# A fused attention kernel: the next batch's x normalized by ScalarE from the table of scales instead of by GpSimd from a copy

## The chip, the core and the metric

The kernel is one program on one core of a Trainium2 chip. A core has five engines that run side by side, each with its own queue of instructions in program order: TensorE (PE; PEld is its weight load), VectorE (DVE), ScalarE (ACT), GpSimd (POOL) and SyncE (SP), which here only issues transfers. They wait for each other through semaphores. The metric is the device time of one execution in microseconds (us). A change of less than 1% of it cannot be told from none here.

## The reference

Four layers work on x, 16 batches of 512 rows of 512 numbers, float32. The change touches the first one and its overlap with the second:

```
x = x + tanh(g_xattn[0]) * attention(layernorm(x), ctx, Wq, bq, Wkv, bkv, Wo, bo)   # 16 heads of 32, 120 keys
x = x + tanh(g_ffn[0])   * routed(layernorm(x), Wg, bg, We, be)                     # gate, argmax of 8 experts, relu(x @ We[e] + be[e])
x = x + tanh(g_xattn[1]) * attention(layernorm(x), ctx, ctx, Wq, bq)                # one head
x = x + tanh(g_ffn[1])   * ternary_linear(layernorm(x), weight, bias)               # quantized input and weight

layernorm(x) = (x - mean(x)) / sqrt(var(x) + 1e-5)       # over the 512 numbers of a row
```

With `istd = 1 / sqrt(var + eps)` and `offset = -mean * istd`, the layernorm of a row is `x * istd + offset`: one multiplication and one addition with two numbers of that row.

## The kernel before

The phases follow each other with barriers between: `prepare` (weights, keys and values, and the pairs istd and offset of every row of the first x, kept in SBUF as the table `x_scales`, 64 tiles by 2), `attend_and_route` (first attention, and the gate of the expert layer), the experts, the second attention, the quantized layer. The change is in `attend_and_route`.

A batch is four tiles of 128 rows (TILES is 4). One iteration b of that phase does the rest of the attention of batch b, the gate of batch b - 1 (route), and the normalizing, turning and first queries of batch b + 1 (prefetch). Iterations 0, 1 and 2 are written out, 3 to 14 run in a loop of two at a time, 15 and 16 are written out and have no prefetch; iteration 0 has no route. Each engine has its own `iteration` function; the order of the calls in it is the order of that engine's queue, written by hand.

The names that matter, with the engine and the line:

- SP, `load_x` L545: the 1 MB load of batch b + 1 into one half of `attend_x`, issued once all four sums of batch b - 1 were added (`sum_done`).
- DVE, `keep_scales` L861: copies the four pairs of a batch out of the table into the small tile `attend_scales`. For batch 0 it stands behind the scaling of the row bo (L942), and that waits until three rows have been loaded (`rows_loaded`).
- POOL, `normalize` L1034: four instructions, one per tile, `attend_x` times scale plus offset into `attend_xn`. It waits for `x_loaded`, for the copied scales, and until the previous batch's tiles have been turned (`x_hi`). Behind it `add_bias` L1041: four additions of the row bo to `attend_x` in place; each waits for the normalized tile. Both stand at the head of POOL's iteration; behind them `normalize_routed` (L1047 to L1056) and `scatter` L1064, which writes the rows of batch b - 1 to their experts by four indirect transfers.
- PE, `turn` L579: four transposes of a tile into one of the two banks of `attend_turns`; the same function turns `attend_xn` and the gate's tiles. It waits until the use of its bank two uses before was emptied (`turn_done`). The order of uses in an iteration is: gate tile 0, gate tile 1, weigh 0, gate tile 2, gate tile 3, weigh 1, x tiles 0 to 3, weigh 2, weigh 3, ranks, counts. So the turn of gate tile 3 waits until weigh 0 has been emptied, by `out_lo` (DVE L837).
- ACT in an iteration: `routed_hi` 0, `query_hi` 2, `routed_hi` 1, `out_hi` 0 (L747), `weights_of` 1 (L740: four exponentials, each with a read of its sum behind it), `gate_mass` 0 (L753, waits for DVE's `gate_best` 0), `query_hi` 3 (L734), `routed_hi` 2 and 3, `out_hi` 1, then batch b + 1's `x_hi` (L722).
- DVE around there: `gate_best` 0, `share_values` 1 (L851 and L854: the product of `attend_v` and `attend_share`, both in SBUF), `query_lo` 3 (L830, waits for `query_hi` 3), `out_lo` 0 (L837), `routed_lo` 2 (L816).

Of the kernel before, what the change touches and what calls it, by code (L numbers as in the profile page):

```python
# [61 lines left out]
def wait_apart(eng, sem, n, passed):  # L62


    wait(eng, sem, n)
    if not isinstance(n, int):
        eng.sem_inc(passed, 1)
# [375 lines left out]
def attend_and_route(nc, hold, t, consts, keep):  # L443


    with ExitStack() as ctx:
# [1 line left out]
        wq, wo, wg = hold["wq"], hold["wo"], hold["wg"]  # L448
        bq_cols, bo_row, bg_row = mem.sbuf("bq_cols", [P, CHUNKS]), mem.sbuf("bo_row", [P, D]), mem.sbuf("bg_row", [P, D])
        x = mem.sbuf("x", [P, 2, TILES, D])  # L450
        scales = mem.sbuf("scales", [P, TILES, 2])
        half = mem.sbuf("half", [P, TILES])
        xn = mem.sbuf("xn", [P, TILES, D])
        x_t = [mem.sbuf(f"x_t_{h}", [P, CHUNKS, SEQ], F32R) for h in ("hi", "lo")]
# [24 lines left out]
        turns = mem.psum("turns", [P, 2, CHUNKS, P])  # L479

        S = {n: mem.sem(n) for n in (
            "rows_loaded", "row_scaled", "x_loaded", "k_loaded0", "k_loaded1", "v_loaded", "filled", "scales_kept", "xn_ready",
            "x_biased", "sum_ready", "sum_done", "turn_ready", "turn_done", "x_hi", "q_hi", "scored", "shifted", "weighed", "inverted", "v_ready", "out_hi",
            "stats1_made", "moments1_made", "spread1_made", "mean1_turned", "istd1_made", "offset1_made",
            "xn1_ready", "x1_hi", "best_made", "best_turned", "best_found", "massed", "expert_read",
# [231 lines left out]
        @block.scalar  # L717
        def _(act):
            def turned_hi(use, out, done):
                n, bank = use  # L720
                act.wait_ge(S["turn_ready"], n + 1)
                act.activation(out, turns[:, bank], ACT.Copy).then_inc(S[done], 1)  # L722

            def x_hi(uses, i):
                turned_hi(uses["x", i], x_t[0][:, :, i * P:(i + 1) * P], "x_hi")

            def routed_hi(uses, i):
                turned_hi(uses["routed", i], x1_t[0][:, i % 2], "x1_hi")

            def query_hi(uses, b, m):  # L730
                n, bank = uses["query", m]
                act.wait_ge(S["sum_ready"], n + 1)
                wait(act, S["scored"], GROUPS * b + m - 1)
                act.activation(q[0][:, m % 2, :], sums[:, bank, :], ACT.Identity,  # L734
                               bias=bq_cols[:, m:m + 1]).then_inc(S["q_hi"], 1)

            def weights_of(b, m):
                act.wait_ge(S["shifted"], GROUPS * b + m + 1)
                for g in range(GROUP):
                    act.activation(weights[0:KEYS, m % 2, g, :], score[0:KEYS, g, :], ACT.Exp,  # L740
                                   bias=shift[0:KEYS, m % 2, g:g + 1],
                                   accum_out=total[0:KEYS, m % 2, g:g + 1]).then_inc(S["weighed"], 1)

            def out_hi(uses, m):
                n, bank = uses["weigh", m]
                act.wait_ge(S["turn_ready"], n + 1)
                act.activation(out_t[0][:, m, :], turns[:, bank].rearrange("p c n -> p (c n)"), ACT.Copy  # L747
                               ).then_inc(S["out_hi"], 1)

            def gate_mass(b, i):  # L750
                act.wait_ge(S["best_turned"], TILES * b + i + 1)
                act.wait_ge(S["best_found"], TILES * b + i + 1)
                act.activation(logits[:, i % 2, :], logits[:, i % 2, :], ACT.Exp, bias=minus_best[:, i:i + 1],  # L753
                               accum_out=mass[:, i:i + 1]).then_inc(S["massed"], 1)

            act.wait_ge(S["rows_loaded"], 16 * 3)
            for i in range(TILES):
                x_hi(FIRST_TURNS, i)
            for m in range(2):
                query_hi(FIRST_SUMS, 0, m)  # L760

            weights_of(0, 0)

            def iteration(b, odd, s, r, route, attend, prefetch):
                p = b - 1
                if route:
                    routed_hi(r, 0)
                if attend:
                    query_hi(s, b, 2)
                if route:  # L770
                    routed_hi(r, 1)
                if attend:
                    out_hi(r, 0)
                    weights_of(b, 1)
                if route:
                    gate_mass(p, 0)
                if attend:
                    query_hi(s, b, 3)
                if route:
                    routed_hi(r, 2)  # L780
                    routed_hi(r, 3)
                if attend:
                    out_hi(r, 1)
                if prefetch:
                    x_hi(r, 0)
                if attend:
                    weights_of(b, 2)
                if prefetch:
                    for i in range(1, TILES):
                        x_hi(r, i)  # L790
                if attend:
                    out_hi(r, 2)
                if route:
                    gate_mass(p, 1)
                if attend:
                    weights_of(b, 3)
                if prefetch:
                    query_hi(s, b + 1, 0)
                if route:
                    gate_mass(p, 2)  # L800
                if attend:
                    out_hi(r, 3)
                if prefetch:
                    query_hi(s, b + 1, 1)
                    weights_of(b + 1, 0)
                if route:
                    gate_mass(p, 3)

            iterations(act, iteration)

        @block.vector
        def _(dve):
# [42 lines left out]
                                  share[0:KEYS, m % 2, :].unsqueeze(2).broadcast_to([KEYS, GROUP, HEAD]), ALU.mult  # L855
                                  ).then_inc(S["v_ready"], 1)

            def keep_scales(b):

                wait_apart(dve, S["xn_ready"], TILES * b, passed)  # L860
                dve.tensor_copy(scales[:], keep["x_scales"][:, bass.ds(TILES * b, TILES), :]).then_inc(S["scales_kept"], 1)  # L861

            def gate_logits(uses, b, i):
                n, bank = uses["gate", i]
                dve.wait_ge(S["sum_ready"], n + 1)
# [74 lines left out]
            dve.wait_ge(S["counted"], 1)  # L940
            dve.wait_ge(S["rows_loaded"], 16 * 3)
            dve.tensor_scalar(bo_row[:], bo_row[:], consts["gates"][:, 0:1], None, ALU.mult).then_inc(S["row_scaled"], 1)  # L942
            keep_scales(0)
            for i in range(TILES):
                x_lo(FIRST_TURNS, 0, i)
            for m in range(2):
# [5 lines left out]
            def iteration(b, odd, s, r, route, attend, prefetch):  # L952
                p, logits_at = b - 1, {}
                if route:
                    routed_lo(r, p, 0)
                if prefetch:
                    keep_scales(b + 1)
                if attend:
                    peaks(b, 1)
                if route:  # L960
# [63 lines left out]
        def _(pool):  # L1024
            pool.memset(half[:], -0.5).then_inc(S["filled"], 1)
            pool.wait_ge(S["filled"], 1)

            def normalize(b, odd):

                wait_apart(pool, S["x_loaded"], 16 * (b + 1), passed)  # L1030
                wait_apart(pool, S["scales_kept"], b + 1, passed)
                wait_apart(pool, S["x_hi"], TILES * b, passed)
                for i in range(TILES):
                    pool.tensor_scalar(xn[:, i, :], x[:, odd, i, :], scales[:, i, 0:1], scales[:, i, 1:2],  # L1034
                                       ALU.mult, ALU.add).then_inc(S["xn_ready"], 1)
                pool.wait_ge(S["row_scaled"], 1)

            def add_bias(b, odd):
                for i in range(TILES):
                    pool.wait_ge(S["xn_ready"], TILES * b + i + 1)  # L1040
# [23 lines left out]
                    pool.indirect_dma_start(t["routed"], bass.IndirectOffsetOnAxis(ap=place[:, i:i + 1], axis=0),  # L1064
                                            x1[:, odd, i, :], None).then_inc(S["scattered"], 16)

            normalize(0, 0)
            add_bias(0, 0)

            def iteration(b, odd, s, r, route, attend, prefetch):  # L1070
                if prefetch:
                    normalize(b + 1, 1 - odd)
                    add_bias(b + 1, 1 - odd)
                if attend:
                    for i in range(TILES):
# [831 lines left out]
```

## Time and profile before

| what | value |
|---|---|
| runs | 1791.46, 1802.07, 1804.30 us; median 1802.07 |
| the profiled execution | 1793.78 us, of it the span of the trace 1792.0 us |
| busy over the span | PE 82%, DVE 71%, ACT 47%, POOL 36% |
| granted TensorE clock | 0.925 of full speed, mean over the span |
| first and last L1034 (POOL normalize) | 304.2 to 995.1 us, 64 instructions, median 0.766 us |
| L1041 (POOL add_bias) | 64 instructions, median 1.277 us |
| L861 (DVE copy of the scales) | 16 instructions, median 0.164 us |
| L854 (DVE product of v and share) | 64 instructions, shortest 0.291, median 0.293, longest 6.508 us |

"Busy" is a share of the whole span, over phases with different limits; what a change in this phase is worth is read from the waits in it. In the rows below a row of the timeline gives the start, the duration, the engine, the line, the operation and its tiles; "x4" is a run of four that the view merges, and the brackets at the end give how long the engine sat idle ahead of it and what released it. The durations of neighbouring instructions of one engine overlap a little, so that the distance of their starts is what an instruction costs in a full queue.

### The profile page before, as it was taken

What the parts mean: (1) busy time and instruction counts of PE and PEld (TensorE: products, weight loads), DVE (VectorE), ACT (ScalarE), POOL (GpSimd) and SP (SyncE); (2) the same over time, 40 slices, a digit from 0 to 9 for tenths busy, and PEclk for the clock granted to TensorE, in tenths of its full rate; (3) what the DMA queues carried; (4) which work ended last, traced back from release to release, by engine and by line L of the source; (5) the groups of instructions that cost most, each with busy time, mean ns of one, the idle gap of its engine ahead of it and who ended that gap; (6) DMA issues with size and microseconds to landing.
All of it is one profiled execution on the core that took longest, in us unless ns stands there. A gap on an engine that the chain in (4) does not pass through costs nothing. (4 is left out here: it accounts for less than half of the span.)

```text
span 1792.0 us, 29591 instructions
## 1 busy us (share of the span) xinstructions
PE 1474.2 (82%) x7697; PEld 1064.3 (59%) x7713; DVE 1265.6 (71%) x2513; ACT 835.5 (47%) x1712; POOL 649.9 (36%) x1120
## 2 busy tenths in 40 slices
PE   3898884899899999999999983099999647777388
PEld 2676663476677777777777752077777535555233
DVE  5555553478878888888888864367777628889587
ACT  3222221443445554554445531354555347777388
POOL 0011112134444444444444424146666601111198
PEclk9899997799999999999999987599999868899699
DMA  6688886111111111111111103835455354542045
GB/s 216 154 200 202 199 196 145 40 41 59 65 65 64 63 63 63 58 57 57 52 51 53 60 24 104 294 114 151 145 153 150 115 185 149 164 143 69 25 182 193
DMA packets 92226, 205.31 MB, mean 115 GB/s; under 512 B 13200, under 2 KB 13200, under 8 KB 92176
## 3 DMA queue, kind: packets, MB, share of 16 engines
q1 hardware_dynamic: 80016, 164.62, 31.9%
q0 software_dynamic: 12160, 40.09, 5.9%
q8 instruction: 23, 0.38, 0.1%
q14 instruction: 27, 0.22, 0.0%
HBM read 120.29 MB, written 84.39 MB: 114 GB/s over the span
## 5 line engine op out<-in xcount | busy, mean ns | idle before, releaser
L740 ACT ACTIVATE attend_weights<-attend_score,attend_shift 120x512 f32<-120x512 f32 x256 | 172.8, 694 | 68.0 <-DVE attend_shift L844 68.0
L722 ACT ACTIVATE attend_x_t_hi<-attend_turns 128x512 fp32r<-128x512 f32 x128 | 74.7, 600 | 203.2 <-PE attend_turns L579 203.1
L1047 POOL TENSOR_SCALAR attend_spread<-attend_moments 128x1 f32<-128x1 f32 x64 | 15.1, 235 | 405.6 <-DVE attend_moments L937 404.4
L844 DVE TENSOR_REDUCE attend_shift<-attend_score 120x4 f32<-120x2048 f32 x64 | 146.1, 2283 | 3.3 <-PE attend_score L616 3.3
L74 PE MATMUL experts_sums<-experts_w_hi,experts_x_t_lo 128*128 x288 | 120.3, 418 | 14.1 <-DVE experts_inner L1272 7.1
L816 DVE TENSOR_TENSOR attend_x_t_lo<-attend_turns,attend_x_t_hi 128x512 fp32r<-128x512 f32 x128 | 86.6, 687 | 53.9 <-ACT attend_x_t_hi L722 52.5
L76 PE MATMUL experts_sums<-experts_w_hi,experts_x_t_hi 128*128 x288 | 113.5, 394 | 0.0
L75 PE MATMUL experts_sums<-experts_w_lo,experts_x_t_hi 128*128 x288 | 112.9, 392 | 0.0
L74 PE MATMUL attend_sums<-attend_x_t_hi,wq_lo 128*128 128x512 f32 x256 | 107.2, 419 | 1.4 <-DVE attend_x_t_lo L816 1.4
L74 PE MATMUL attend_sums<-wo_hi,attend_out_t_lo 128*128 128x512 f32 x256 | 104.5, 408 | 2.7 <-DVE attend_out_t_lo L837 2.7
L74 PE MATMUL attend_sums<-wg_hi,attend_x_t_lo 128*128 128x512 f32 x256 | 104.6, 409 | 2.3 <-DVE attend_x_t_lo L816 2.3
L579 PE MATMUL attend_turns<-ident,attend_xn 128*128 128x128 f32 x512 | 77.1, 286 | 33.7 <-POOL attend_xn L1034 20.5
L1310 ACT ACTIVATE experts_inner<-experts_inner 128x512 f32<-128x512 f32 x72 | 45.5, 632 | 126.8 <-DVE experts_inner L1272 126.8
L76 PE MATMUL attend_sums<-attend_x_t_hi,wq_hi 128*128 128x512 f32 x256 | 102.5, 400 | 0.0
L75 PE MATMUL attend_sums<-attend_x_t_lo,wq_hi 128*128 128x512 f32 x256 | 102.5, 400 | 0.0
L1172 POOL DMA_INDIRECT results<-experts_x,experts_to x72 | 79.5, 1105 | 59.5 <-issue 46.8
L1320 PE MATMUL experts_turns<-ident,experts_xn 128*128 128x128 f32 x288 | 43.8, 276 | 69.5 <-ACT experts_xn L1291 69.5
L76 PE MATMUL attend_sums<-wo_hi,attend_out_t_hi 128*128 128x512 f32 x256 | 100.9, 394 | 0.0
L76 PE MATMUL attend_sums<-wg_hi,attend_x_t_hi 128*128 128x512 f32 x256 | 100.5, 392 | 0.0
L75 PE MATMUL attend_sums<-wg_lo,attend_x_t_hi 128*128 128x512 f32 x256 | 100.3, 392 | 0.0
L75 PE MATMUL attend_sums<-wo_lo,attend_out_t_hi 128*128 128x512 f32 x256 | 100.3, 392 | 0.0
L579 PEld LDWEIGHTS attend_turns<-ident,attend_xn 128*128 128x128 f32 x512 | 61.2, 145 | 63.3 <-POOL attend_xn L1034 21.8
(265 smaller groups left out, 4281.2 us busy)
## 6 DMA issues: line engine op xcount, KB each, us to landing
experts_x<-routed SPq DMA_DIRECT2D x72, 258.0 KB, 3.2
x<-results SPq DMA_DIRECT2D x16, 1028.0 KB, 7.2
prepare_x<-in_x SPq DMA_DIRECT2D x16, 1024.0 KB
attend_x<-in_x SPq DMA_DIRECT2D x16, 1024.0 KB
out_x<-x SPq DMA_DIRECT2D x64, 256.0 KB
experts_raw<-in_L_ffn_We SPq DMA_DIRECT2D x8, 1024.0 KB, 5.5
v_pairs<-prepare_v SPq DMA_DIRECT2D x16, 480.0 KB
k_pairs<-prepare_k_t SPq DMA_DIRECT2D x16, 480.0 KB
```

The costliest lines, as they stand in the source:

```text
L74: pe.matmul(out, left_lo, right_hi, start=first, stop=False)
L75: pe.matmul(out, left_hi, right_lo, start=False, stop=False)
L76: return pe.matmul(out, left_hi, right_hi, start=False, stop=last)
L579: last = pe.transpose(turns[:, bank, c, :], source[:, c * P:(c + 1) * P], consts["ident"][:])
L722: act.activation(out, turns[:, bank], ACT.Copy).then_inc(S[done], 1)
L740: act.activation(weights[0:KEYS, m % 2, g, :], score[0:KEYS, g, :], ACT.Exp, bias=shift[0:KEYS, m % 2, g:g + 1], accum_out=total[0:KEYS, m ...
L816: dve.tensor_tensor(lo, turns[:, bank], hi.bitcast(F32), ALU.subtract).then_inc(S["turn_done"], 1)
L844: dve.tensor_reduce(shift[0:KEYS, m % 2, :], score[0:KEYS], AX_X, ALU.max, negate=True).then_inc(S["shifted"], 1)
L1047: pool.tensor_scalar(spread1[:, i:i + 1], moments1[:, i, 1:2], EPS, None, ALU.add).then_inc(S["spread1_made"], 1)
L1172: pool.indirect_dma_start(t["results"], bass.IndirectOffsetOnAxis(ap=to[:, k:k + 1], axis=0), x[k][:, 0:RESULT], None).then_inc(stored[k], 16)
L1310: act.activation(inner[k % 2][:], inner[k % 2][:], ACT.Relu).then_inc(clipped, 1)
L1320: last = pe.transpose(turns[:, k % 2, c, :], xn[k % 2][:, c * P:(c + 1) * P], consts["ident"][:])
```

## The change

The tile `attend_scales`, its copy on DVE and the semaphore for it are gone. The four normalizing instructions move from POOL to ACT, with the same arithmetic (`x * scale + bias`), the scale and bias read straight from the table at an index that depends on b. On ACT the first of them stands between `out_hi` 0 and `weights_of` 1, the other three between `weights_of` 1 and `gate_mass` 0. For batch 0 all four stand ahead of everything that ACT does in this phase, ahead of its wait for the rows too. POOL keeps `add_bias`. The wait for the scaled row bo stands once, ahead of the first of them.

```diff
-        scales = mem.sbuf("scales", [P, TILES, 2])
...
@@ scalar
+            def normalize(b, odd, i):
+                act.wait_ge(S["x_loaded"], 16 * (b + 1))
+                wait(act, S["x_hi"], TILES * b)
+                at = bass.ds(TILES * b + i, 1)
+                act.activation(xn[:, i, :], x[:, odd, i, :], ACT.Identity, bias=keep["x_scales"][:, at, 1],
+                               scale=keep["x_scales"][:, at, 0]).then_inc(S["xn_ready"], 1)
+
+            for i in range(TILES):
+                normalize(0, 0, i)
             act.wait_ge(S["rows_loaded"], 16 * 3)
...
                 if attend:
                     out_hi(r, 0)
+                if prefetch:
+                    normalize(b + 1, 1 - odd, 0)
+                if attend:
                     weights_of(b, 1)
+                if prefetch:
+                    for i in range(1, TILES):
+                        normalize(b + 1, 1 - odd, i)
                 if route:
                     gate_mass(p, 0)
@@ vector
-            def keep_scales(b):
-
-                wait_apart(dve, S["xn_ready"], TILES * b, passed)
-                dve.tensor_copy(scales[:], keep["x_scales"][:, bass.ds(TILES * b, TILES), :]).then_inc(S["scales_kept"], 1)
...
-            keep_scales(0)
...
-                if prefetch:
-                    keep_scales(b + 1)
@@ gpsimd
-            def normalize(b, odd):
-
-                wait_apart(pool, S["x_loaded"], 16 * (b + 1), passed)
-                wait_apart(pool, S["scales_kept"], b + 1, passed)
-                wait_apart(pool, S["x_hi"], TILES * b, passed)
-                for i in range(TILES):
-                    pool.tensor_scalar(xn[:, i, :], x[:, odd, i, :], scales[:, i, 0:1], scales[:, i, 1:2],
-                                       ALU.mult, ALU.add).then_inc(S["xn_ready"], 1)
-                pool.wait_ge(S["row_scaled"], 1)
...
-            normalize(0, 0)
+            pool.wait_ge(S["row_scaled"], 1)
             add_bias(0, 0)
...
                 if prefetch:
-                    normalize(b + 1, 1 - odd)
                     add_bias(b + 1, 1 - odd)
```

ACT's queue in iteration 1, before (L747 is `out_hi` 0, L740 `weights_of` 1, L753 `gate_mass` 0, L734 `query_hi` 3, L722 `routed_hi` 2 and 3):

```order
L747 ACTIVATE attend_out_t_hi<-attend_turns 128x512
L740 ACTIVATE attend_weights,attend_total<-attend_score,attend_shift 120x512 x4
L753 ACTIVATE attend_logits,attend_mass<-attend_logits,attend_minus_best 128x512
L734 ACTIVATE attend_q_hi<-attend_sums,attend_bq_cols 128x512
L722 ACTIVATE attend_x_t_hi<-attend_turns 128x512 x2
```

The same stretch of ACT's queue in the changed kernel (lines there are one lower; L759 is the new `normalize`):

```order
L746 ACTIVATE attend_out_t_hi<-attend_turns 128x512
L759 ACTIVATE attend_xn<-attend_x,x_scales 128x512
L739 ACTIVATE attend_weights,attend_total<-attend_score,attend_shift 120x512 x4
L759 ACTIVATE attend_xn<-attend_x,x_scales 128x512 x3
L752 ACTIVATE attend_logits,attend_mass<-attend_logits,attend_minus_best 128x512
L733 ACTIVATE attend_q_hi<-attend_sums,attend_bq_cols 128x512
```

Four instructions now stand between `out_hi` 0 and `gate_mass` 0, one of them ahead of the exponentials.

POOL's queue from the end of iteration 1 into iteration 2, before (L1056 is the last of `normalize_routed`, L1064 the scatter):

```order
L1056 TENSOR_SCALAR attend_xn<-attend_x 128x512
L1064 DMA routed<-attend_x,attend_place 67584x516 x4
L1034 TENSOR_SCALAR attend_xn<-attend_x,attend_scales 128x512 x4
L1041 TENSOR_TENSOR attend_x<-attend_x,attend_bo_row 128x512 x4
L1047 TENSOR_SCALAR attend_spread<-attend_moments 128x1
```

And in the changed kernel:

```order
L1052 TENSOR_SCALAR attend_xn<-attend_x 128x512
L1060 DMA routed<-attend_x,attend_place 67584x516 x4
L1037 TENSOR_TENSOR attend_x<-attend_x,attend_bo_row 128x512 x4
L1043 TENSOR_SCALAR attend_spread<-attend_moments 128x1
L1044 TENSOR_SCALAR attend_minus_mean<-attend_moments 128x1
```

The four additions of the row now stand directly behind the scatter.

## Rows read from the trace of the kernel before

**Rows 1.** Windows view: busy us (x instructions), clock, DMA share, GB/s.
```profile
core 0: us, PE busy (x) PEld busy (x) DVE busy (x) ACT busy (x) POOL busy (x), PEclk, DMA share, GB/s
600.00:648.00 48.00, 47.59 (x279) 34.34 (x280) 39.04 (x75) 23.84 (x58) 19.98 (x32) 1.00 0.18 64
456.00:504.00 48.00, 43.91 (x235) 31.47 (x234) 38.52 (x63) 19.76 (x49) 19.76 (x32) 0.93 0.14 55
342.00:343.00 1.00, 0.81 (x4) 0.40 (x2) 0.00 (x0) 1.00 (x3) 0.00 (x0) 0.50 0.00 0
```

**Rows 2.** Timeline of SP's queue: the loads of x.
```profile
295.58 0.40 SPq L545 DMA_DIRECT2D attend_x<-in_x  x1
...
369.26 0.39 SPq L545 DMA_DIRECT2D attend_x<-in_x  x1
415.43 0.38 SPq L545 DMA_DIRECT2D attend_x<-in_x  x1
467.91 0.39 SPq L545 DMA_DIRECT2D attend_x<-in_x  x1
521.52 0.38 SPq L545 DMA_DIRECT2D attend_x<-in_x  x1
...
659.93 0.39 SPq L545 DMA_DIRECT2D attend_x<-in_x  x1
706.18 0.38 SPq L545 DMA_DIRECT2D attend_x<-in_x  x1
```

**Rows 3.** Timeline of DVE at the product of v and share, iterations 7, 2 and 3.
```profile
670.24 0.65 DVE L854 TENSOR_TENSOR attend_v_shared<-attend_v,attend_share 120x128 f32<-120x128 f32 x1
...
672.28 0.68 DVE L837 TENSOR_TENSOR attend_out_t_lo<-attend_turns,attend_out_t_hi 128x512 fp32r<-128x512 f32 x1
...
425.77 6.51 DVE L854 TENSOR_TENSOR attend_v_shared<-attend_v,attend_share 120x128 f32<-120x128 f32 x1
...
432.86 0.67 DVE L837 TENSOR_TENSOR attend_out_t_lo<-attend_turns,attend_out_t_hi 128x512 fp32r<-128x512 f32 x1
...
478.22 6.13 DVE L854 TENSOR_TENSOR attend_v_shared<-attend_v,attend_share 120x128 f32<-120x128 f32 x1
```

**Rows 4.** Timeline of POOL: iterations 2, 7, and 1.
```profile
424.18 3.03 POOL L1034 TENSOR_SCALAR attend_xn<-attend_x,attend_scales 128x512 f32<-128x512 f32 x4
427.18 4.94 POOL L1041 TENSOR_TENSOR attend_x<-attend_x,attend_bo_row 128x512 f32<-128x512 f32 x4
...
669.11 3.18 POOL L1034 TENSOR_SCALAR attend_xn<-attend_x,attend_scales 128x512 f32<-128x512 f32 x4
...
374.79 3.04 POOL L1034 TENSOR_SCALAR attend_xn<-attend_x,attend_scales 128x512 f32<-128x512 f32 x4 [2.25 <-DMA attend_x<-in_x]
```

**Rows 5.** Timeline of PE: the turn of gate tile 3, iterations 7 and 2.
```profile
673.45 0.60 PE L579 MATMUL attend_turns<-ident,attend_xn 128*128 128x128 f32 x4
...
433.69 0.84 PE L579 MATMUL attend_turns<-ident,attend_xn 128*128 128x128 f32 x4 [4.43 <-DVE attend_out_t_lo L837]
```

**Rows 6.** Timeline of ACT in iteration 7.
```profile
665.34 0.70 ACT L740 ACTIVATE attend_weights<-attend_score,attend_shift 120x512 f32<-120x512 f32 x1
...
670.15 0.73 ACT L753 ACTIVATE attend_logits<-attend_logits,attend_minus_best 128x512 f32<-128x512 f32 x1 [2.00 <-DVE attend_best_at L879]
```

**Rows 7.** Timeline of ACT in the second attention's phase: its four normalizing instructions.
```profile
1491.50 2.92 ACT L1591 ACTIVATE context_xn<-x,context_scales 128x512 f32 x4
```

**Rows 8.** Timeline of POOL, DVE and PE at the start of the phase.
```profile
304.18 3.04 POOL L1034 TENSOR_SCALAR attend_xn<-attend_x,attend_scales 128x512 f32<-128x512 f32 x4 [8.50 <-DVE attend_scales L861]
...
303.39 0.49 DVE L942 TENSOR_SCALAR attend_bo_row<-attend_bo_row,gates 128x512 f32<-128x512 f32 x1 [7.68 <-DMA attend_bq_cols<-in_L_xattn_bq]
...
311.04 0.79 PE L74 MATMUL attend_sums<-attend_x_t_hi,wq_lo 128*128 128x512 f32 x1 [1.41 <-DVE attend_x_t_lo L816]
```

**Rows 9.** Timeline of ACT and PE in iteration 0.
```profile
336.12 0.71 ACT L734 ACTIVATE attend_q_hi<-attend_sums,attend_bq_cols 128x512 fp32r<-128x512 f32 x1
...
341.15 1.65 PE L579 MATMUL attend_turns<-ident,attend_xn 128*128 128x128 f32 x8 [2.17 <-DVE attend_out_t_lo L837]
```

More of the change, by code:

```diff
@@ L481, in attend_and_route @@
         S = {n: mem.sem(n) for n in (
-            "rows_loaded", "row_scaled", "x_loaded", "k_loaded0", "k_loaded1", "v_loaded", "filled", "scales_kept", "xn_ready",
+            "rows_loaded", "row_scaled", "x_loaded", "k_loaded0", "k_loaded1", "v_loaded", "filled", "xn_ready",
             "x_biased", "sum_ready", "sum_done", "turn_ready", "turn_done", "x_hi", "q_hi", "scored", "shifted", "weighed", "inverted", "v_ready", "out_hi",
```

## The prediction

> **What bounds the kernel now.** I read the windows view first. In an undisturbed stretch of the phase that is changed, PE is busy 47.59 of 48 us at full granted clock, DVE 39.04, ACT 23.84, POOL 19.98 [rows 1]. So PE sets the pace, and a microsecond taken off POOL or DVE, or put on ACT, counts only if PE waits for it. A second stretch differs: PE 43.91 of 48 at clock 0.93. Something holds PE there.
>
> The loads of x on SP mark the iterations, one each. The ordinary distance is 706.18 - 659.93 = 46.25 us, but 415.43 to 467.91 is 52.48 and 467.91 to 521.52 is 53.61 [rows 2]. Iterations 2 and 3 are thus 6.2 and 7.4 us too long, 13.6 together.
>
> The timeline of DVE names the cause. The product of v and share (L854), median 0.293 us over its 64 instructions, took 6.51 us in iteration 2 and 6.13 in iteration 3 [rows 3]. POOL ran its four normalizing instructions and its four additions from 424.18 to 432.12 [rows 4], and L854 ended at 425.77 + 6.51 = 432.28, just behind them. Behind it DVE's queue holds `query_lo` 3 and `out_lo` 0 (432.86 to 433.53), and PE's turn of gate tile 3 had to wait for the latter: 4.43 us idle, released at 433.69, 1.57 us after POOL's end [rows 5]. In iteration 7 the product also fell into POOL's run, took 0.65 us, and PE did not wait [rows 3, 4, 5]. The same mild wait, 0.64 to 0.90 us, stands in the other eleven of iterations 1 to 14. So a product of two SBUF tiles on DVE that meets POOL's elementwise run waits, mostly up to the end of one POOL instruction, twice in 14 until the whole run was over.
>
> The Trainium skill ("SBUF — State Buffer", section "Who interferes with whom") says that a DVE instruction with two SBUF inputs contends with a GpSimd instruction that reads SBUF, and that the second to issue is blocked until the first has finished. The trace agrees for the mild cases; the 6.51 us, past the ends of six POOL instructions, is more than that. By this rule nothing in either kernel would be blocked for a whole run, and the sum below would lose its term for remaining blocks: 1791 instead of 1797.
>
> **The parts of the change.** The profiled execution took 1793.78 us; the median of the runs is 8.3 above it. I sum against the first.
>
> *Start.* POOL's first normalizing began at 304.18, released by DVE's copy of the scales, which stood behind the scaling of bo at 303.39, which waited for three small loads [rows 8]. Now ACT needs only x. That load was issued at 295.58 [rows 2]. In iteration 1 the same load was issued at 369.26 and POOL, waiting for it, began at 374.79, 5.53 later [rows 2, 4]; so x is there at about 301.1, bounds 300.6 (5.0 later) and 303.4 (all loads together). From the first normalizing to PE's first query went 311.04 - 304.18 = 6.86 us; on ACT the first `x_hi` stands behind all four, some 0.7 us more. New query at 301.1 + 7.6 = 308.7, a gain of 2.3; I take 2.1, bounds 0 and 2.8.
>
> *Four instructions on ACT.* The nearest row is the second attention's own normalizing of the same shape on ACT: 2.92 us for four [rows 7], so 2.9.
>
> *Iteration 0.* It has no gate work. The four stand ahead of `query_hi` 3, at 336.12 with no idle time ahead of it, and through DVE's queue ahead of `out_lo` 1, for which PE already waited 2.17 us at 341.15 [rows 9]. The whole 2.9 arrives on PE. Bounds 1 (some overlap that I miss) and 4.5: after that wait the granted clock was at the lower of its two levels, 0.50 or 1.2 GHz, at 342 [rows 1], and a longer wait can lengthen that.
>
> *Iterations 1 to 14.* In iteration 7 `weights_of` 1 began at 665.34. x, issued at 659.93, is there by 665.46, so ACT waits 0.1, then needs 2.9 for the four; but ahead of `gate_mass` 0 it was idle 2.00 us for DVE [rows 6], which swallows as much. `gate_mass` 0 and `query_hi` 3 behind it come 0.1 + 2.9 - 2.0 = 1.0 later, and so do DVE's `query_lo` 3 and `out_lo` 0. That ended at 672.96; PE's turn began at 673.45 and could have begun at 673.12, by the 0.16 us that the same step took in iteration 2 (433.53 to 433.69) [rows 3, 5]. Slack 0.33, so PE stalls 0.7 us. PE's queue is full all through the iteration, so I expect nothing to swallow it: 14 times 0.7 = +9.8. Bounds: 0 (a slack I don't see) and 14 times 1.5 = 21, were x to land 0.8 later.
> `weights_of` 1 itself is late by 0.8 and ends near 669; `share_values` 1 on DVE behind `gate_best` starts at 670 anyway. The new x tiles are ready by 671, five us before PE turns the first.
>
> *What leaves POOL and DVE.* The 3.0 us of L1034 per batch are worth nothing by themselves: nobody waited for them after the start. `add_bias` fills most of that place: it starts directly behind the scatter, at 669.11 in iteration 7, where L1034 began, and its tiles are normalized in time. `keep_scales` costs 0.16 us and stands in DVE's queue where DVE waits for `routed_hi` 1 a little later: 0.
>
> *The collision.* POOL's run is now 4.94 us instead of 8: 669.11 to 674.05. The product still asks at 670.24, inside it. A mild wait, up to the end of one addition (1.27 us at most), ends before 671.6 and costs nothing, since `query_lo` 3 waits for ACT until 672.6. The two long blocks of the trace disappear: -13.6. When one happens in the new kernel, PE's turn comes at 674.05 + 1.57 = 675.6, a stall of 2.2 instead of 0.7, plus what the clock loses. In iterations 2 and 3 the loss beyond the idle time was 1.8 us and about 3; for a stall half as long I take 1.5. So 3.0 per block. Two in 14 as before: +6. Bounds: no block, 0; a block in each, the third rival.
>
> Sum: 1793.8 - 2.1 + 2.9 + 9.8 - 13.6 + 6.0 = 1796.8. The median of before lies 8.3 us above its profile. I can't see why; if it is one more long block (6.8 each), that block would cost 3 in the new kernel. So the median is put 2 to 3 above the sum: **1799 us**, 3 below the old median.
>
> **Rivals.**
> 1. *Clean arbitration.* Additions instead of normalizing leave the product always a mild wait. For: the run is 3 us shorter, and 12 of 14 were mild before. Against: the instructions stand as densely as before. 1796.8 - 6 = 1791. The skill's rule above would give this.
> 2. *ACT's delay is hidden.* The turn's slack, or x landing early, swallows 0.7 us, and blocks are gone: 1791 - 9.8 = 1781. Against: PE is busy 47.59 of 48 and the 2.00 us of ACT's slack are spent already.
> 3. *Blocked in every iteration, slower.* The product asks 1.1 us into POOL's run, now inside its first addition; if an addition, unlike L1034 in iterations 4 to 14, lets nobody in, DVE waits until 674.05 each time. It decides from the share of iterations in which that happens: 14 stalls of 2.2 are 30.8, so 1793.8 - 2.1 + 2.9 - 13.6 + 30.8 = 1812, and with 1.5 us of clock each 1833. For: long blocks happened, and both times POOL's additions ran through. Against: in iteration 1 the product met the additions alone and took only 0.88 us.
> 4. *The change moves nothing.* Blocks and delay cancel by exact repetition of the old pattern; near 1802.
>
> **Chances.** Forecast 0.50, its own range 1790 to 1808; clean 0.20; hidden 0.08; blocked each time 0.15; nothing moves 0.07. The range takes in the clean case and the lower half of the blocked one: 1785 to 1822. One per cent of 1802 is 18 us, about what can be told from no change. Below 1784: the hidden case and a tail of the clean one, 0.13. Above 1820: most of the blocked case, 0.13. Between: 0.74.
>
> **What would show it.** In the new trace: ACT's first normalizing near 301 and PE's first query near 309 (start); in iteration 0 PE's wait near 5 us; in an ordinary iteration PE's idle time of about 0.7 us ahead of the turn of gate tile 3, released by `out_lo`, and a distance of x loads of 46.9 to 47.0; L854's longest duration at most 4 us, and the number of such rows. The forecast is wrong if PE shows no idle time there, if the loads' distance stays 46.25, or if L854 is long in most iterations.

## The result: 1.1% slower, by the rival that was given 15%

The changed kernel takes 1819.01 us (median of 4 runs, 1816.99 to 1823.88), the kernel before 1801.99 (4 runs, 1791.46 to 1804.30). The medians differ by 17.0 us, 0.9%; the ratio of the means is 1.011, 95% interval 1.0066 to 1.0154. The forecast was 1799 us, 3 us faster; the time lies inside the range of 1785 to 1822, but it moved the other way. The profiled execution took 1819.50 us, 25.7 more than the profiled one of before; the two spans differ by 25.7 too. Executions more than 1.5% above the fastest of their kernel are left out of the ratios, and the trace of h2 alone is of such a one.

The page of the changed kernel begins so; the columns are busy time, its share of the span and the number of instructions:

```profile
span 1817.7 us, 29604 instructions
...
PE 1478.7 (81%) x7697; PEld 1059.4 (58%) x7713; DVE 1285.3 (71%) x2497; ACT 880.7 (48%) x1776; POOL 602.2 (33%) x1056
```

The work moved as planned: 64 instructions from POOL to ACT, 16 copies less on DVE. PE's work is the same. But DVE is busy 20 us longer (1285.3 against 1265.6) although it has less to do: that is time in which an instruction of DVE is open and waits.

The loads of x on SP mark the iterations (timeline of SP's queue):

```profile
370.24 0.39 SPq L544 DMA_DIRECT2D attend_x<-in_x  x1
416.84 0.38 SPq L544 DMA_DIRECT2D attend_x<-in_x  x1
465.03 0.39 SPq L544 DMA_DIRECT2D attend_x<-in_x  x1
512.38 0.38 SPq L544 DMA_DIRECT2D attend_x<-in_x  x1
560.55 0.39 SPq L544 DMA_DIRECT2D attend_x<-in_x  x1
609.02 0.39 SPq L544 DMA_DIRECT2D attend_x<-in_x  x1
659.13 0.39 SPq L544 DMA_DIRECT2D attend_x<-in_x  x1
...
1003.96 0.38 SPq L544 DMA_DIRECT2D attend_x<-in_x  x1
```

Before, the ordinary distance was 46.25 us, with two long ones [rows 2]. Now the first four are 46.6, 48.2, 47.4 and 48.2, and from there on each is about 48.5 or about 50.2. From the first row here to the last it is 633.7 us; the same stretch of before was 614.2. That is 19.5 of the 25.7 us. Of the rest, 3.8 come between the last load and PE's last instruction of this phase (it begins with the last prefetching iteration), 1.4 after that, 0.7 ahead of this phase, and 0.3 from its start and iteration 0 together.

The product of v and share on DVE (now L868) in one iteration, with POOL's run of additions and the turn on PE behind it (timelines of the three engines, one row each):

```profile
863.98 5.06 POOL L1037 TENSOR_TENSOR attend_x<-attend_x,attend_bo_row 128x512 f32<-128x512 f32 x4
...
865.31 3.89 DVE L868 TENSOR_TENSOR attend_v_shared<-attend_v,attend_share 120x128 f32<-120x128 f32 x1
...
870.51 0.65 PE L578 MATMUL attend_turns<-ident,attend_xn 128*128 128x128 f32 x4 [1.82 <-DVE attend_out_t_lo L851]
```

The product of 0.29 us asks 1.33 us into POOL's run, which ends at 869.04, and ends at 869.20. PE's turn comes 1.5 us after POOL's end, as it did in iteration 2 of before [rows 4, 5]. This happened in 11 iterations of 14 (2 and 5 to 14). In 1 and 3 the product got in after 0.8 and 1.2 us, and in 4 it took its ordinary 0.29 us. These three are the ones in which POOL's additions did not follow each other directly: POOL waited for ACT's next normalized tile, 2.07, 0.24 and 0.51 us. Iteration 4 (timelines of POOL and DVE):

```profile
521.60 1.30 POOL L1037 TENSOR_TENSOR attend_x<-attend_x,attend_bo_row 128x512 f32<-128x512 f32 x1
523.40 3.78 POOL L1037 TENSOR_TENSOR attend_x<-attend_x,attend_bo_row 128x512 f32<-128x512 f32 x3 [0.51 <-ACT attend_xn L759]
...
522.94 0.29 DVE L868 TENSOR_TENSOR attend_v_shared<-attend_v,attend_share 120x128 f32<-120x128 f32 x1
```

The product stands in the gap between the first addition and the second.

And this is why the distances are 48.5 in some iterations and 50.2 in others (windows view; the columns are those of [rows 1]):

```profile
806.44:854.99 48.55, 46.26 (x265) 32.95 (x265) 40.50 (x72) 25.78 (x60) 16.90 (x29) 1.00 0.15 59
854.99:905.22 50.23, 47.89 (x265) 33.67 (x265) 40.74 (x72) 25.82 (x60) 16.80 (x29) 0.97 0.15 57
...
872.00:875.00 3.00, 3.00 (x17) 1.34 (x14) 3.00 (x3) 0.62 (x2) 0.00 (x0) 0.51 0.00 0
```

Both iterations have the same 265 matmuls and the same wait of 1.8 to 1.9 us. In the second the granted clock fell to 0.5, the lower of its two levels (1.2 GHz), for three microseconds soon after the wait, and PE was busy 1.6 us longer for the same work. That is iteration 11; the same happened in 6, 9 and 13, and in no other of 1 to 14.

### The profile page after: what moved, and what is told of

Same layout as the page of the kernel before. It is cut to its first block and busy times, and to the rows that moved or that the text cites. A ratio compares the mean times of both kernels' runs of the same rounds, so it can differ in the third digit from the quotient of the medians.

```text
span 1817.7 us, 29604 instructions
## 1 busy us (share of the span) xinstructions
PE 1478.7 (81%) x7697; PEld 1059.4 (58%) x7713; DVE 1285.3 (71%) x2497; ACT 880.7 (48%) x1776; POOL 602.2 (33%) x1056
## 5 line engine op out<-in xcount | busy, mean ns | idle before, releaser
L830 DVE TENSOR_TENSOR attend_x_t_lo<-attend_turns,attend_x_t_hi 128x512 fp32r<-128x512 f32 x128 | 86.5, 687 | 52.6 <-ACT attend_x_t_hi L721 50.6
```

The lines of the kernel that those rows point to most:

```text
L830: dve.tensor_tensor(lo, turns[:, bank], hi.bitcast(F32), ALU.subtract).then_inc(S["turn_done"], 1)
```

## The experiments

The theory: DVE's product, which reads and writes SBUF alone, is held as long as POOL's elementwise instructions follow each other without a gap, and this in most iterations is the loss. The first rival: ACT's four instructions themselves cost it. All times below are ratios to the kernel before on the same chip, since its median was 1773 and 1774 us on two chips and 1796 to 1802 on the others; most of the difference lies ahead of this phase (the first load of x stands at 276.9 us in e1 and at 296.3 in the changed kernel). "Held" counts the iterations 1 to 14 in which the product lasted over 1.6 us; the distance is the ordinary one of the loads of x from iteration 5 on.

| run | what is different | ratio (95%) | held | distance, us |
|---|---|---|---|---|
| changed kernel | | 1.011 (1.0066 to 1.0154) | 11 | 48.5, 50.2 |
| f1 | changed kernel again | 1.012 (1.0049 to 1.0192) | 11 | 48.5, 50.1 |
| f2 | kernel before again | 1.0007 (0.9966 to 1.0047) | 2 | 46.2 |
| e1 | changed, additions wait for the product | 0.9984 (0.9965 to 1.0002) | 0 | 46.9 |
| e3 | e1, ACT's four in idle places | 0.9963 (0.994 to 0.9985) | 0 | 46.5 |
| e4 | changed, additions 0.5 us later | 1.0209 (1.0168 to 1.0249) | 13 | 49.0, 50.6 |
| f4 | changed, product by a scalar column | 1.0309 (1.0232 to 1.0386) | 14 | 51.6, twice 53.0 |
| g1 | changed, gaps in POOL's additions | 0.9982 (0.9956 to 1.0008) | 0 | 46.9 |
| h1 | changed, one gap | 0.9971 (0.9953 to 0.9989) | 0 | 46.9 |
| e2 | before, POOL waits for the product | 0.9933 (0.9907 to 0.9959) | 0 | 46.2 |
| g2 | before, gaps in POOL's run | 0.9932 (0.9905 to 0.996) | 0 | 46.2 |
| f3 | e2, batch 0 on ACT | 0.9893 (0.9824 to 0.9963) | 0 | 46.2 |
| h2 | g2, batch 0 on ACT | 0.9905 (0.9879 to 0.993) | 0 | 46.2 |

**e1: the two can't meet.**

```diff
                 if prefetch:
+                    pool.wait_ge(S["v_ready"], GROUPS * b + 2)
                     add_bias(b + 1, 1 - odd)
```

> The changed kernel, with one more wait on GpSimd: the additions of the row bo for batch b + 1 start only when VectorE's product of v and share for group 1 of batch b is done, so the two can't meet. Theory (the collision): the changed kernel's loads of x stand 48.2 to 50.2 us apart because that product is held for the whole run of additions (3.9 us) in most iterations. Without the collision no such product lasts over 0.35 us, the distance falls to 46.7 to 47.3 us (what stays is ScalarE's delay of 0.4 to 1.1), and the time to 1794 to 1800, some 22 below the changed kernel's 1819. Rival (ScalarE): the four normalizing instructions in ScalarE's queue cost the time themselves; then the product gets short, but the distance stays over 48 and the time over 1812.

Measured: ratio 0.9984, distance 46.9; the time in us was not 1794 to 1800 but 1770.4, since the chip was another. The tile query on the product (shortest, median and longest duration in ns of 64) says that nothing is held:

```profile
L868 DVE TENSOR_TENSOR attend_v_shared<-attend_v,attend_share x64: 291/292/319, 305.3 to 1038.0; 120x128 f32<-120x128 f32 x64
```

against, in the changed kernel:

```profile
L868 DVE TENSOR_TENSOR attend_v_shared<-attend_v,attend_share x64: 291/293/3936, 323.1 to 1081.5; 120x128 f32<-120x128 f32 x64
```

The collision is worth 1.3% of the time, some 23 us, more than the whole loss. What is left over 46.2 is 0.7 us an iteration, and e3 tests whether that is ACT's part. In e1 it shows on PE's weight load, which for the turn of gate tile 3 waited for `out_lo` 0 (timeline of PEld; ACT's queue in the same iteration with it):

```profile
686.16 0.82 ACT L759 ACTIVATE attend_xn<-attend_x,x_scales 128x512 f32<-128x512 f32 x1
...
689.54 2.23 ACT L759 ACTIVATE attend_xn<-attend_x,x_scales 128x512 f32<-128x512 f32 x3
691.66 0.72 ACT L752 ACTIVATE attend_logits<-attend_logits,attend_minus_best 128x512 f32<-128x512 f32 x1
...
694.48 0.42 PEld L578 LDWEIGHTS attend_turns<-ident,attend_xn 128*128 128x128 f32 x4 [0.58 <-DVE attend_out_t_lo L851]
```

`gate_mass` 0 (L752) has no idle time left ahead of it, where it had 2.00 us before [rows 6].

**e2: the same wait in the kernel before.**

```diff
                 if prefetch:
+                    pool.wait_ge(S["v_ready"], GROUPS * b + 2)
                     normalize(b + 1, 1 - odd)
```

> The kernel before, with one more wait on GpSimd: its normalizing and additions for batch b + 1 start only when the product of v and share for group 1 of batch b is done. Theory (the collision): the two iterations of 52.5 and 53.6 us go back to 46.2, the spread of the kernel before (1791 to 1804) shrinks, and the time is 1778 to 1786. Rival: the long products are not what held TensorE there, or GpSimd's later start costs as much (its x tiles come 1.5 us later, TensorE wants the first 5 us after them); then 1790 to 1802.

Measured: 0.9933, all distances from iteration 1 on 46.1 to 46.6, median 1760.0 against 1772.7. The two held products of before cost about 12 us (7 to 17 by the interval). The expectation was 0.987 to 0.991 as a ratio, so the gain is under it and at the edge of the rival's numbers; the distances are the theory's. The part of the expectation on the spread fell: 10 runs span 1754.7 to 1767.7, 13 us, as wide as the four runs of before on the first chip, and both traces of before (the first one and f2's) show exactly two held products. So these do not make the spread.

**e3: ACT's four in its idle places.** On top of e1:

```diff
+                if attend:
+                    weights_of(b, 1)
                 if prefetch:
-                    normalize(b + 1, 1 - odd, 0)
-                if attend:
-                    weights_of(b, 1)
-                if prefetch:
-                    for i in range(1, TILES):
+                    for i in range(2):
                         normalize(b + 1, 1 - odd, i)
...
                     routed_hi(r, 2)
+                if prefetch:
+                    for i in range(2, TILES):
+                        normalize(b + 1, 1 - odd, i)
+                if route:
                     routed_hi(r, 3)
```

> As the run e1, and ScalarE's four normalizing instructions moved into its idle places: two behind the exponentials of group 1 (ahead of gate_mass 0, where it was idle 2.0 us), two between routed_hi 2 and 3 (idle 2.0 us). Theory: ScalarE's part of the loss is the delay of query_hi 3, 0.4 to 1.1 us an iteration; with it gone the distance of the loads is 46.2 and the time 8 to 14 us below e1, 1782 to 1788. Rival: TensorE has slack for ScalarE's delay once the collision is gone; then e3 equals e1 within 3 us.

Measured: the distance went from 46.9 to 46.5, not to 46.2, and the time from 1770.4 to 1764.9. Over half of the 0.7 us is gone by moving ACT's instructions alone, so at least that much is ACT's; the gain is 5.5 us, over the rival's 3 and under the 8 to 14 expected. Where the last 0.3 us an iteration goes was not followed.

**e4: additions half a microsecond later.**

```diff
+                    pool.memset(pause[:], 0.0)
                     add_bias(b + 1, 1 - odd)
```

> The changed kernel with a fill of an unused 128x512 tile (about 0.53 us on GpSimd) ahead of the four additions of each batch. It adds work, and moves the product of v and share from the first instants of the second addition into the first addition. Theory (where the request falls decides): in the changed kernel's trace the two products that asked during the first addition (iterations 1 and 3) got in at its end, and all eleven that asked during the second were held to the end of the run; so nearly all products last at most 1.3 us here, the distance is 46.8 to 47.4 and the time 1795 to 1802, faster for more work. Rival (dense additions let nobody in wherever the request falls): products of 4.4 us, distance 49 to 50.5, time 1820 to 1832.

Measured: 1.0209, worse. The product now asks 0.8 us into the run, during the first addition, and is held all the same (timelines of POOL and DVE):

```profile
606.63 0.55 POOL L1069 MEMSET attend_pause<- 128x512 f32 x1
607.12 5.03 POOL L1038 TENSOR_TENSOR attend_x<-attend_x,attend_bo_row 128x512 f32<-128x512 f32 x4
...
607.93 4.38 DVE L869 TENSOR_TENSOR attend_v_shared<-attend_v,attend_share 120x128 f32<-120x128 f32 x1
```

My idea that the place of the request in the run decides, read off two iterations of one trace, fell; its rival's numbers (4.4 us, 1820 to 1832, distances 49 to 50.5) are what came, with the time counted as a ratio. The distances are 0.5 us longer than the changed kernel's, by the 0.5 us more of the hold, and the longer one comes more often: six of the nine from iteration 5 to 13, against four of nine. The one iteration of 14 that is not held is the first, where POOL again waited for ACT between two additions (2.08 us).

**f1 and f2: both kernels again on one chip.**

> The changed kernel unaltered, on the chip of this group. The kernel before took 1802 us on one chip and 1772.7 on another, so a ratio holds only within a chip. Theory (the collision): most products of v and share are held for the run of additions here too, about 10 of 14; ratio to the kernel before 1.010 to 1.025. Rival: how often the product is held is an accident of the first chip; then fewer than 5 of 14 are held and the ratio is 0.995 to 1.005.

> The kernel before unaltered, for its trace on this chip. Theory: its time varies by the number of products held for a whole run of GpSimd's (6 us each, PE loses 6 to 7 us); 2 of 14 in the first trace, here 0 to 4, and the distance of the loads of x is 46.2 us in every other iteration.

Measured: 1.012, 11 held; and 1.0007, 2 held, in iterations 2 and 3 as in the first trace. In both kernels the same iterations are held as in the first traces, so this is no accident of a run. f2 asked for 0 to 4 and gives 2 again.

**f4: the product by a scalar column.**

```diff
-                dve.tensor_tensor(v_shared[0:KEYS, m % 2], v[0:KEYS, m * P:(m + 1) * P].rearrange("p (g d) -> p g d", d=HEAD),
-                                  share[0:KEYS, m % 2, :].unsqueeze(2).broadcast_to([KEYS, GROUP, HEAD]), ALU.mult
-                                  ).then_inc(S["v_ready"], 1)
+                for g in range(GROUP):
+                    last = dve.tensor_scalar(v_shared[0:KEYS, m % 2, g, :], v[0:KEYS, m * P + g * HEAD:m * P + (g + 1) * HEAD],
+                                             share[0:KEYS, m % 2, g:g + 1], None, ALU.mult)
+                last.then_inc(S["v_ready"], 1)
```

> The changed kernel, with VectorE's product of v and share written as four multiplications of a 120x32 piece by a scalar column (one SBUF tensor and a pointer each) instead of one instruction with two SBUF tensors. GpSimd and ScalarE stay as in the changed kernel. Theory (two SBUF tensors at once need what GpSimd's additions hold): none is held, distance 46.9, ratio 0.998 as in e1. Rival (any VectorE instruction that reads and writes SBUF alone is held, as a fast mode also uses it): held again, distance over 48, ratio 1.01 to 1.03.

Measured: 1.0309, distance 51.6. The rival came. The four instructions together, timeline of DVE:

```profile
634.75 4.98 DVE L869 TENSOR_SCALAR attend_v_shared<-attend_v,attend_share 120x32 f32<-120x32 f32 x4
```

Two SBUF tensors are not needed for an instruction of DVE to be held by POOL: one tensor and a column are held too. In these 4.98 us the first of the four pieces alone is open for 4.54, and the others follow in 0.2 us each behind the additions. Iteration 1 is different: its four pieces end at 382.62, 383.87, 385.12 and 385.27, the first three 0.04 us behind the end of an addition each, though these additions follow each other directly. So one of the 14 in the table is a row of short waits. Part of the loss is plain work, 0.68 us for four instead of 0.29 for one where POOL is idle. The Trainium skill, "SBUF — State Buffer", section "Who interferes with whom", has `tensor_scalar` on its list of instructions that can take the pair of ports that VectorE shares with GpSimd; the trace agrees, with 4.98 us for four that take 0.68 us alone.

**g1 and g2: gaps.** The theory in its sharper form: DVE gets in only between two POOL instructions with a gap between them, and a wait for the end of the one ahead makes such a gap. (The "only" is too strong for the kernel before, as said at the end of the next section.)

```diff
                     pool.wait_ge(S["xn_ready"], TILES * b + i + 1)
+                    wait(pool, S["x_biased"], TILES * b + i)
                     pool.tensor_tensor(x[:, odd, i, :], x[:, odd, i, :], bo_row[:], ALU.add
```

> The changed kernel, where each of GpSimd's four additions also waits until the one ahead of it has finished. Nothing is reordered, GpSimd's run gets 0.1 to 0.2 us longer per addition, and the product of v and share still asks inside it. Theory (VectorE gets in only where GpSimd leaves a gap between two instructions, and back-to-back additions leave none): every product is let in at the next end of an addition, so none lasts over 1.6 us, the distance of the loads of x is 46.7 to 47.2, and the ratio to the kernel before is 0.995 to 1.000 as in e1. Rival (the hold is by the queue of instructions, not by gaps): products of about 4 us as before, distance over 48, ratio 1.01 or more.

Measured: 0.9982, the same as e1, and the longest product of 64:

```profile
L868 DVE TENSOR_TENSOR attend_v_shared<-attend_v,attend_share x64: 291/292/1141, 306.7 to 1038.8; 120x128 f32<-120x128 f32 x64
```

POOL's four additions take 5.60 instead of 5.04 us, and the kernel is 1.3% faster for it. From iteration 5 on the product starts within 0.1 us of the first addition's end and takes 0.29 us, in the gap itself. In iteration 2 it asked inside the second addition and was let in at its end (timelines of POOL and DVE):

```profile
407.61 5.60 POOL L1038 TENSOR_TENSOR attend_x<-attend_x,attend_bo_row 128x512 f32<-128x512 f32 x4
...
409.36 1.14 DVE L868 TENSOR_TENSOR attend_v_shared<-attend_v,attend_share 120x128 f32<-120x128 f32 x1
```

In the kernel before, with the same wait ahead of each normalizing instruction as well:

> The kernel before with the same waits between GpSimd's instructions, the four normalizing ones included. Theory (gaps): in both traces of the kernel before, iterations 2 and 3 were held 6.1 to 6.5 us and cost 13 to 14 us together; with gaps no product lasts over 1.6 us, all distances are 46.1 to 46.6 and the ratio is 0.991 to 0.995, as in e2. Rival: these two stay long and the ratio is 1.00.

Measured: 0.9932, equal to e2's 0.9933, though here POOL's run still meets the product.

```profile
L854 DVE TENSOR_TENSOR attend_v_shared<-attend_v,attend_share x64: 291/293/1216, 304.3 to 1024.2; 120x128 f32<-120x128 f32 x64
```

**h1: one gap.**

```diff
+                    if i == 2:
+                        pool.wait_ge(S["x_biased"], TILES * b + i)
```

> The changed kernel with a single wait in GpSimd's run of additions: only the third waits until the second has finished. In the changed kernel the product of v and share asks at the start of the second addition and is held to the end of the fourth. Theory (one gap is enough): it gets in at the end of the second addition, so products last about 1.5 us, the distance of the loads of x is 46.7 to 47.2, ratio to the kernel before 0.995 to 1.001, as with gaps everywhere (0.998). Rival (the request is settled otherwise, every boundary needs its wait): products of 2.7 to 3.9 us and a ratio of 1.005 or more.

Measured: 0.9971, and from iteration 5 on every product lasts 1.34 to 1.46 us. Timelines of POOL and DVE:

```profile
658.72 5.26 POOL L1039 TENSOR_TENSOR attend_x<-attend_x,attend_bo_row 128x512 f32<-128x512 f32 x4
...
660.08 1.37 DVE L868 TENSOR_TENSOR attend_v_shared<-attend_v,attend_share 120x128 f32<-120x128 f32 x1
```

It asks as the second addition begins and ends just behind it, at the one place where a gap was put. This trace also has one distance of 50.2, in iteration 4, without a held product: x landed late there and ACT, which waits for it ahead of the exponentials, stood still.

```profile
512.93 0.82 ACT L759 ACTIVATE attend_xn<-attend_x,x_scales 128x512 f32<-128x512 f32 x1 [2.08 <-DMA attend_x<-in_x]
```

In the changed kernel's own trace the same wait was 1.42 us in iteration 4, whose distance is 48.2 without a held product, and 0 to 0.33 from iteration 5 on. In the kernel before, where POOL waited for x behind the scatter, the distance of iteration 4 is an ordinary 46.1.

**f3 and h2: the part of the change that pays.** The kernel before with e2's wait, or with g2's gaps, and batch 0 alone normalized by ACT from the table:

```diff
+            act.wait_ge(S["x_loaded"], 16)
+            for i in range(TILES):
+                act.activation(xn[:, i, :], x[:, 0, i, :], ACT.Identity, bias=keep["x_scales"][:, i, 1:2],
+                               scale=keep["x_scales"][:, i, 0:1]).then_inc(S["xn_ready"], 1)
             act.wait_ge(S["rows_loaded"], 16 * 3)
...
-                pool.wait_ge(S["row_scaled"], 1)
...
-            normalize(0, 0)
+            pool.wait_ge(S["row_scaled"], 1)
             add_bias(0, 0)
```

> The run e2 (GpSimd normalizes, and starts behind the product) with one part of the change: batch 0 alone is normalized by ScalarE straight from the table. Theory: this is worth the 2.7 us by which the first query came earlier in the changed kernel's trace (12.8 instead of 15.5 us after the first load) and costs nothing later, so the time is 2 to 3 us below e2's ratio of 0.9933, i.e. 0.991 to 0.993, and the best so far. Rival: the gain is lost again while PE waits for the keys or for the clock; then equal to e2.

> The kernel before with gaps between GpSimd's instructions (as g2, ratio 0.993) and batch 0 normalized by ScalarE from the table (as f3, 0.989). The two should add: g2's ratio less 2.7 us, 0.991 to 0.992, within 0.002 of f3, on whose chip the kernel before was slower. If the gap's waits cost GpSimd's chain anything that matters, it is 0.995 or more.

Measured: 0.9893 and 0.9905, the latter with the narrower interval, 0.9879 to 0.993. Both intervals lie below 1, so both are faster than either kernel, than the one before by about 1%. From the first load of x to the second, which is issued when batch 0's queries are through, it takes 22.6 us in f3 and 25.4 in f2 on the same chip: 2.8 us, and no later iteration gives it back. Whether f3 or h2 is the better one the intervals don't tell.

## Why the prediction was wrong

*The start* was right in kind and size: 2.1 us predicted, 2.7 measured. The first normalizing and PE's first query in the changed kernel:

```profile
301.41 2.93 ACT L759 ACTIVATE attend_xn<-attend_x,x_scales 128x512 f32<-128x512 f32 x4 [16.56 <-DMA attend_x<-in_x]
...
309.04 0.79 PE L74 MATMUL attend_sums<-attend_x_t_hi,wq_lo 128*128 128x512 f32 x1 [1.41 <-DVE attend_x_t_lo L830]
```

The first load was issued at 296.27 here; the query came 12.8 us behind it, against 15.5 [rows 2, 8]. The four took 2.93 us, by the nearest row's 2.92 [rows 7].

*Iteration 0*: 2.9 predicted, 3.2 measured (distance 52.4 against 49.2). The size is right and the place is not. The wait that was to grow from 2.17 us to about 5 is still 2.17; a new wait of 2.21 stands one turn earlier, where PE did not wait before, and PE is busy 1.1 us longer (42.6 against 41.5) at a lower mean clock, 0.80 against 0.83:

```profile
338.96 0.63 PE L578 MATMUL attend_turns<-ident,attend_xn 128*128 128x128 f32 x4 [2.21 <-DVE attend_out_t_lo L851]
...
341.76 1.94 PE L578 MATMUL attend_turns<-ident,attend_xn 128*128 128x128 f32 x8 [2.17 <-DVE attend_out_t_lo L851]
```

*Iterations 1 to 14*: 0.7 predicted, 0.7 measured where nothing else hides it (e1, g1). So these three terms would have given about 10 us of loss, and the blocks of the kernel before, counted at 13.6, were worth about 12 in e2, which its interval of 7 to 17 does not tell from 13.6.

*The collision* is the step that failed. "When one happens" was priced at 3.0 us, which is somewhat high: over the 46.9 of e1, the held iterations cost 1.6 at full clock and 3.2 where the clock fell. But I took "two in 14 as before", +6, and it was 11 of 14. Six of them cost 1.6, four cost 3.2, and the last, by the time from the last load to PE's last instruction of the phase (116.0 against 113.8 in e1), 2.3: together about 25 us. Put in place of the 6, the sum gives about 1816 for the profiled execution's 1819.5. Of what is missing, 1.2 us are iteration 4, where x came late.

Why two in 14 was a bad guess could be read in the trace of before. All twelve mild waits but one were at the normalizing instructions, at one and the same boundary of the run. Both times in which DVE had missed that boundary, it stayed out through all of POOL's additions, and those additions are what the changed kernel leaves in this place. The one mild wait at additions, in iteration 1, I used as an argument against the third rival; the changed kernel has that mild case in iteration 1 too, behind a wait of POOL for ACT, and it says nothing of the later ones.

*The third rival* had the mechanism and the sum: 1812 without the clock, 1833 with it in each. The measured 1819 lies between, since the clock fell in four iterations and 3 of 14 were not held. One detail differs: the product asked 1.3 us into the run, as the second addition began, and not 1.1 us into it. The rival was given 0.15; a time above 1820 was given 0.13, and 1819 is just short of it.

*The other rivals*: clean arbitration (1791) did not come by itself, but e1 and g1 are that case made by hand, at 0.998 of the kernel before. Hidden delay (1781) is refuted by e1's 46.9. The clean case was also what follows from the rule that the prediction takes from the Trainium skill ("SBUF — State Buffer", section "Who interferes with whom"), that the second to issue is blocked until the first has finished. Where POOL leaves gaps, the traces agree (1.34 to 1.46 us in h1). Where it leaves none, the 3.9 us of the changed kernel go past the ends of the second and the third addition, and the measurement decides: the waiting engine is passed over at each end.

Open: why POOL's normalizing run lets DVE in at the end of its second instruction in iterations 4 to 14 of the kernel before, while additions don't, and why its iteration 1 was let in among additions without a gap. Both come back in its second trace, so something settles them, but no run here varied it. In the changed kernel the three iterations that are not held are those with a gap, though no trace shows that the gap is the reason, and in 1 and 3 it stands ahead of the addition in which the product asked, not behind it. Iteration 1 is let in in every trace, in f4 piece by piece, and it is the one iteration of 1 to 14 in which no scatter stands just ahead of POOL's run; whether that decides was not tried. Why the clock falls in some held iterations and not in others is open too; in the two windows shown the waits of PE for `out_lo` 0 are nearly the same, 1.86 and 1.82 us.

## What to carry to other kernels

Where GpSimd runs several elementwise instructions in a row, look on VectorE for short SBUF-only instructions whose longest duration is far over their median; a wait of GpSimd for its own previous instruction costs 0.1 to 0.2 us and lets VectorE in. Taking work off an engine can lengthen another engine's wait, because what remains on the first moves to another place: ask what stands there now and who meets it. And a rate of collisions counted in one kernel doesn't carry over to another mix of instructions; sort the cases by what they collided with first.

## What the runs showed of the hardware that I had not expected

A VectorE instruction of 0.29 us stayed open 3.5 to 6.5 us behind three to six GpSimd instructions of 0.76 and 1.25 us each, passed over at the end of each of them but the last, and 1.4 us once a single gap was made. It was so for two SBUF tensors and for one tensor with a scalar column. The pattern is the same in both traces of each of the two kernels, down to the iterations in which it fails to appear.
